# Small loads moved to ScalarE's queue, bias chains rearranged, four PSUM banks for the expert weights, tail fills at the counts, and 39 expert tiles in a gated attention and expert block

## The edit

- Eleven small loads move from SyncE's DMA queue to ScalarE's, in two groups with a semaphore each: six that the first pair needs, and five (bv, bo, the two gates, br) that are awaited at step 1. The loads of b1 and b2 move to ScalarE's queue too, behind them.
- The biases of q and k are split into parts in place, without the tile `add_part`, in the setup. The widened v bias and its matmuls go to steps 1 and 2, and the split of the output bias goes to step 2.
- b1 and b2 share one tile of five rows; their split is three VectorE operations, one in each of steps 4, 5 and 6, in place of six ahead of step NP + 3.
- Expert weights go through four PSUM banks (the two of `score_ps` and the two of `scoreT_ps`) from step NP + 2 on, 14 of the 16 blocks in the steps and two after the table's matmuls.
- ScalarE issues its four tail fills in step COUNTED + 1, ahead of that step's weight copies.
- 39 tiles are worked on, not 40.

```diff
+        W_LOOP = 2 * NE - 2
@@ run_tiles
-                        if is_turn(i + o):
+                        if is_turn(i + o) and TB * (i + o) + buf < NT - 1:
@@ weights_of
-            first = NP + 3
+            first = NP + 2
             steps = NP + LAST - first
-            return range(2 * NE * (n - first) // steps, 2 * NE * (n + 1 - first) // steps) \
-                if isinstance(n, int) and n >= first else ()
+            return range(W_LOOP * (n - first) // steps, W_LOOP * (n + 1 - first) // steps) if n >= first else ()
+        def weight_bank(w):
+            return (hid_ps[:, w % 2], scoreT_ps[:, (w % 2) * 512:(w % 2 + 1) * 512])[w // 2 % 2]
@@ scalar
+            early(pad8[:, :], pad)
+            early(bqk_raw[:, 0, :], bq.rearrange("(a b) -> a b", a=1).to_broadcast([P, E]))
+            early(bqk_raw[:, 1, :], bk.rearrange("(a b) -> a b", a=1).to_broadcast([P, E]))
+            early(wr_raw[:, :], Wr)
+            early(halfmask[0:T, :], amask)
+            early(halfmask[T:P, :], amask)
+            later(bv_col[:, :], bv.rearrange("(a b) -> a b", b=1))
+            later(bo_all[:, :], bo.rearrange("(a b) -> a b", a=1).to_broadcast([P, E]))
+            later(gates[:, 0:1], g_x.rearrange("(a b) -> a b", a=1).to_broadcast([P, 1]))
+            later(gates[:, 1:2], g_f.rearrange("(a b) -> a b", a=1).to_broadcast([P, 1]))
+            later(br_all[:, :], br.rearrange("(a b) -> a b", a=1).to_broadcast([P, NE]))
...
+            def clear_tails():
+                act.wait_ge(s("counts_int"), 1)
+                for e in range(1, NE, 2):
+                    n = act.value_load(counti[0:1, e:e + 1], min_val=0, max_val=e * REGION + B * T)
+                    act.dma_start(rows_dram[bass.ds(n, P), :], filler[:, :]).then_inc(s("fill"), 16)
             def work(n, phase):
+                if n == 1:
+                    act.wait_ge(s("ld_setup"), 16 * N_LATE)
+                    nc.scalar.activation(gates[:], gates[:], ACT.Tanh).then_inc(s("gates_set"), 1)
                 step(n, phase)
+                if n == COUNTED + 1:
+                    clear_tails()
                 for w in weights_of(n):
-                    act.wait_ge(s("ewT_done"), w + 1)
-                    dst, cols = (w1hi if w < NE else w2T), slice((w % NE) * F, (w % NE + 1) * F)
-                    nc.scalar.copy(dst[:, cols], hid_ps[:, w % 2]).then_inc(s("ew_hi"), 1)
+                    keep_weights(w)
@@ vector
+            def split(values, cols, name):
+                low = [add_rest[:, part, 0:cols.stop - cols.start] for part in range(2)]
+                v.tensor_copy(adds[:, cols], values).then_inc(s(name), 1)
+                dve.wait_ge(s(name), 1)
+                v.tensor_tensor(low[0], values, adds[:, cols], ALU.subtract).then_inc(s(name), 1)
+                dve.wait_ge(s(name), 2)
+                v.tensor_copy(adds[64:128, cols], low[0][64:128]).then_inc(s(name), 1)
+                v.tensor_copy(adds[32:64, cols], low[0][32:64]).then_inc(s(name), 1)
+                dve.wait_ge(s(name), 3)
+                v.tensor_tensor(low[1][64:128], low[0][64:128], adds[64:128, cols], ALU.subtract).then_inc(s(name), 1)
+                dve.wait_ge(s(name), 5)
+                v.tensor_copy(adds[64:128, cols], low[1][64:128]).then_inc(s(name), 1)
...
+            def expert_biases(part):
+                if part == 0:
+                    dve.wait_ge(s("ld_late"), 32)
+                    v.tensor_copy(bhl[0:FC + 1, :], brows[:]).then_inc(s("b_set"), 1)
+                if part == 1:
+                    dve.wait_ge(s("b_set"), 1)
+                    v.tensor_tensor(brest[:], brows[:], bhl[0:FC + 1, :], ALU.subtract).then_inc(s("b_set"), 1)
+                if part == 2:
+                    dve.wait_ge(s("b_set"), 2)
+                    v.tensor_copy(bhl[32:33 + FC, :], brest[:]).then_inc(s("b_set"), 1)
@@ tensor
+            def turn_weights(w):
+                if w == 0:
+                    pe.wait_ge(s("ld_ew"), 32)
+                    pe.wait_ge(s("score_set"), NP)
+                if w == 2:
+                    pe.wait_ge(s("prob_set"), NP)
+                if w >= 4:
+                    pe.wait_ge(s("ew_hi"), w - 3)
+                    pe.wait_ge(s("ew_lo"), min(w - 3, NE))
+                for c in range(FC):
+                    last = tr(weight_bank(w)[:, c * P:(c + 1) * P],
+                              (w1raw if w < NE else w2raw)[:, (w % NE) * FC + c, :], ident[:])
+                last.then_inc(s("ewT_done"), 1)
```

More of the change, by code:

```diff
@@ L96, in gated_block @@
         bo_all = sb("bo_all", [P, P])
-        add_rest = sb("add_rest", [P, 2, 3 * P])
-        add_part = sb("add_part", [P, 3, 3 * P], BF16)
+        add_rest = sb("add_rest", [P, 2, 2 * P])
         adds = sb("adds", [P, 3 * P], BF16)
@@ L120, in gated_block @@
         filler = sb("filler", [P, ROW_W])
[L121 to L127, removed]
+        brows = sb("brows", [FC + 1, NE * P])
+        brest = sb("brest", [FC + 1, NE * P])
+        bhl = sb("bhl", [33 + FC, NE * P], F16)
+        b1pick = sb("b1pick", [33 + FC, FC, P], F16)
+        b2pick = sb("b2pick", [33 + FC, P], F16)
         w1raw = sb("w1raw", [P, NE * FC, P])
@@ L260, in tile_of @@
             return t[:, p, :] if isinstance(p, int) else t[:, bass.ds(p, 1), :].rearrange("p a e -> p (a e)")
-        for name in ("ld_small ld_late ld_w ld_x0 ld_x ld_ew bias0 bias1 fill").split():
+        for name in ("ld_early ld_setup ld_late ld_w ld_x0 ld_x ld_ew bias0 bias1 fill").split():
             s(name)
         N_CONSTS = 11
-        N_SMALL = 11
+        N_EARLY, N_LATE = 6, 5
         for b in range(VB):
@@ L273, in _ @@
         def _(sp):
-            def small(dst, src):
-                sp.dma_start(dst, src).then_inc(s("ld_small"), 16)
             for n, w in enumerate((Wq, Wk, Wv, Wo)):
@@ L286, in _ @@
             load_context(0, 0)
[L287 to L297, removed]
             def load_bias(p, par):
@@ L349, in _ @@
                 load_tile(0, buf)
-            for turn in range(1, NT // TB):
-                for buf in range(TB):
-                    load_tile(turn, buf)
+            for k in range(TB, NT - 1):
+                load_tile(k // TB, k % TB)
             for buf in range(TB):
-                sp.wait_ge(s(f"outs{buf}"), 16 * (NT // TB))
+                sp.wait_ge(s(f"outs{buf}"), 16 * (NT // TB - (buf == TB - 1)))
         @block.gpsimd
@@ L465, in tile_constants @@
                                             ).then_inc(s("b1pick_set"), 1)
+                nc.gpsimd.memset(b2pick[:], 0.0).then_inc(s("b2pick_set"), 1)
+                for part in range(2):
+                    pool.wait_ge(s("b2pick_set"), part + 1)
+                    nc.gpsimd.affine_select(out=b2pick[:], in_=b2pick[:], compare_op=ALU.not_equal, fill=1.0,
+                                            base=-FC - 32 * part, pattern=[[0, P]], channel_multiplier=1
+                                            ).then_inc(s("b2pick_set"), 1)
                 nc.gpsimd.memset(pack[:], 0.0).then_inc(s("pack_set"), 1)
@@ L488, in put_tile, with early, later @@
                 ).then_inc(s(f"outs{buf}"), 16)
-            for nth in range(1, NT // TB + 1):
-                for buf in range(TB):
-                    put_tile(nth, buf)
+            for k in range(NT - 1):
+                put_tile(k // TB + 1, k % TB)
         @block.scalar
         def _(act):
+            def early(dst, src):
+                act.dma_start(dst, src).then_inc(s("ld_early"), 16)
+            def later(dst, src):
+                act.dma_start(dst, src).then_inc(s("ld_setup"), 16)
+            early(pad8[:, :], pad)
[9 more added lines that the diff above has]
+            later(br_all[:, :], br.rearrange("(a b) -> a b", a=1).to_broadcast([P, NE]))
+            act.dma_start(brows[0:FC, :].rearrange("c (e f) -> c e f", e=NE), b1.rearrange("e (c f) -> c e f", f=P)
+                          ).then_inc(s("ld_late"), 16)
+            act.dma_start(brows[FC:FC + 1, :], b2.rearrange("(a e) d -> a (e d)", a=1)).then_inc(s("ld_late"), 16)
             act.wait_ge(s("ident_set"), 1)
@@ L607, in step, with keep_weights @@
                     nc.scalar.copy(row_out[:, slot, W_ID:W_ID + 1].bitcast(I32), at(tok_id, p)).then_inc(s("id_set"), 1)
+            def keep_weights(w):
+                act.wait_ge(s("ewT_done"), w + 1)
+                dst, cols = (w1hi if w < NE else w2T), slice((w % NE) * F, (w % NE + 1) * F)
+                nc.scalar.copy(dst[:, cols], weight_bank(w)).then_inc(s("ew_hi"), 1)
+            def clear_tails():
[3 more added lines that the diff above has]
+                    act.dma_start(rows_dram[bass.ds(n, P), :], filler[:, :]).then_inc(s("fill"), 16)
             def work(n, phase):
+                if n == 1:
+                    act.wait_ge(s("ld_setup"), 16 * N_LATE)
+                    nc.scalar.activation(gates[:], gates[:], ACT.Tanh).then_inc(s("gates_set"), 1)
                 step(n, phase)
```

(87 more changed lines are left out.)

21 lines of the change are left out of this document (1 added, 20 removed).

## What the kernel has to compute

```python
# x: (64, 64, 128), ctx: (64, 64, 128), spatial bias: (64, 16, 64, 64), attn_mask: (64, 64)
q, k, v = heads(layernorm(x) @ Wq.T + bq), heads(ctx @ Wk.T + bk), heads(ctx @ Wv.T + bv)   # 16 heads of 8
scores = q @ k.T * D ** -0.5 + attn_mask
scores = where(pad, -inf, scores) + bias + bias
x = x + tanh(g_xattn) * (softmax(scores) @ v @ Wo.T + bo)
xf = layernorm(x)
expert = argmax(xf @ Wr.T + br)                       # 8 experts, the best one for each token
h = relu(xf @ W1[expert].T + b1[expert])              # 128 -> 512
x = x + tanh(g_ffn) * (h @ W2[expert].T + b2[expert]) # 512 -> 128
```

## Baseline

| | us |
|---|---|
| time, median of 3 runs | 387.46 (386.57 to 388.21) |
| the profiled execution's own time | 387.12 |
| its span | 385.3 |
| TensorE busy | 321.1 (83%) |
| VectorE busy | 243.1 (63%) |
| ScalarE busy | 230.5 (60%) |
| GpSimd busy | 213.6 (55%) |

### Its profile

The page is one execution under the profiler, slowest core; times in us unless marked ns, Lnnn a source line. Parts: engine busy times, 40 slices in busy tenths (PEclk is TensorE's granted clock), DMA queues, the critical chain, the costliest instruction groups (busy, mean ns, idle before and its releaser), DMA issues.

```text
span 385.3 us, 13581 instructions
## 1 busy us (share of the span) xinstructions
PE 321.1 (83%) x4552; PEld 262.4 (68%) x4552; DVE 243.1 (63%) x801; ACT 230.5 (60%) x676; POOL 213.6 (55%) x363
## 2 busy tenths in 40 slices
PE   1158968999999999999999987585399999999991
PEld 0046856878787878787878776374277777777771
DVE  5245635789899999999999897894133333333320
ACT  1035457899989899999999984464123333333330
POOL 7053655667878787878787876362024444443342
PEclk9999989999999999999999998859589999999997
DMA  2652795344353535352535230002212111122100
GB/s 72 148 194 50 236 321 139 90 100 118 94 121 90 129 81 137 77 138 74 137 72 141 65 78 9 18 22 67 58 30 63 49 52 51 50 64 55 51 22 0
DMA packets 85991, 34.31 MB, mean 89 GB/s; under 512 B 70125, under 2 KB 81943, under 8 KB 85926
## 3 DMA queue, kind: packets, MB, share of 16 engines
q1 hardware_dynamic: 83046, 28.84, 29.8%
q0 software_dynamic: 2304, 4.33, 3.3%
q10 hardware_dynamic: 576, 0.28, 0.3%
HBM read 28.48 MB, written 5.48 MB: 88 GB/s over the span
## 4 chain that ended last, share of the span: by engine, by line
PE 56%; ACT 12%; DVE 10%; issue 9%; POOL 5%; DMA 3%; SPq 2%; ACTq 1%; POOLq 0%; DVEq 0%
PE bank L1217 11%; PE scoreT_ps L1049 6%; PE bank L1099 4%; PE score_ps L1204 4%; PE bank L1088 4%; PE score_ps L1199 3%; PE bank L1020 3%; PE scoreT_ps L1051 3%; POOL bias_m L454 3%; PE score_ps L1206 2%; PE score_ps L1205 2%; ACT oU L510 2%; DVE negmax L771 2%; ACT arr L586 2%; ACT row_out L606 2%
## 5 line engine op out<-in xcount | busy, mean ns | idle before, releaser
L484 POOL DMA_INDIRECT out_dram<-ffn_tiles,tile_in x40 | 38.8, 970 | 75.8 <-DVE ffn_tiles L942 73.7
L454 POOL TENSOR_TENSOR bias_m<-bias_in,halfmask 128x1024 f32<-128x1024 f32 x32 | 75.4, 2357 | 3.5 <-DMA bias_in<-in_fside_Bx16xSxS_dram 3.5
L934 DVE TENSOR_TENSOR ffn_tiles<-bank,ffn_tiles 128x128 f16<-128x128 f32 x40 | 11.7, 292 | 66.2 <-ACT ffn_tiles L630 66.2
L1049 PE MATMUL scoreT_ps<-ident,score 128*128 128x128 f32 x256 | 50.5, 290 | 0.5 <-issue 0.4
L1051 PE MATMUL scoreT_ps<-maxT,pick 128*128 128x128 bf16 x256 | 48.2, 227 | 0.0
L1217 PE MATMUL bank<-w2T,ffn_tiles 128*128 x320 | 47.0, 291 | 0.0
L637 ACT ACTIVATE ffn_tiles<-score_ps 128x512 f32<-128x512 f32 x40 | 23.9, 597 | 35.5 <-PE score_ps L1206 35.5
L432 POOL DMA_INDIRECT routed_rows<-row_out,dest x32 | 33.8, 1057 | 20.3 <-issue 16.6
L750 DVE SCALAR_TENSOR_TENSOR score<-bias_m,score_ps 128x1024 f32<-128x1024 f32 x32 | 39.1, 1221 | 6.1 <-POOL bias_m L454 6.0
L1049 PEld LDWEIGHTS scoreT_ps<-ident,score 128*128 128x128 f32 x256 | 38.0, 148 | 4.8 <-issue 1.0
L1217 PEld LDWEIGHTS bank<-w2T,ffn_tiles 128*128 128x128 f32 x320 | 39.4, 194 | 2.7
(11 more groups left out here) (199 smaller groups left out, 874.1 us busy)
## 6 DMA issues: line engine op xcount, KB each, us to landing
bias_in<-in_fside_Bx16xSxS_dram SPq DMA_DIRECT2D x64, 256.0 KB, 3.8
tile_in<-routed_rows SPq DMA_DIRECT2D x40, 68.0 KB, 1.9
ctx_in<-in_ctx_dram SPq DMA_DIRECT2D x32, 64.0 KB, 3.3
w2raw<-in_L_ffn_W_dram SPq DMA_DIRECT2D x1, 2048.0 KB, 16.5
out_dram<-ffn_tiles,tile_in POOLq DMA_INDIRECT x40, 2.2
routed_rows<-row_out,dest POOLq DMA_INDIRECT x32, 3.0
routed_rows<-filler SPq DMA_DIRECT2D x5, 68.0 KB, 1.6
routed_rows<-filler ACTq DMA_DIRECT2D x4, 68.0 KB, 1.6
```

The lines of the kernel that those rows point to most:

```text
L454: nc.gpsimd.tensor_tensor(bias_m[:, b], bias_in[:, b], halfmask[:, :].rearrange("p (a s) -> p a s", a=1).to_broadcast([P, H, T]), ALU.add) ...
L484: nc.gpsimd.indirect_dma_start(out=out_rows, out_offset=bass.IndirectOffsetOnAxis(ap=tile_in[:, buf, W_ID:W_ID + 1].bitcast(U32), axis=0), ...
L1049: mm(o, score[:, b, 2 * r:2 * r + 2, :].rearrange("p h s -> p (h s)"), ident[:], is_transpose=True, start=True, stop=False, skip_group_che ...
```

## Timing with the edit

Faster: a run takes 2.7% less time than it did.

| | us |
|---|---|
| before, median | 387.17 (386.57 to 388.21, 4 runs) |
| after, median | 376.55 (375.40 to 378.31, 4 runs) |
| ratio after / before | 0.9727, 95% interval 0.9681 to 0.9772 |
| the profiled execution's own time | 375.40 |
| its span | 373.7 |

The kernel is 2.7% faster, 10.6 us by the medians. Ratios leave out executions that ran in a slower state; there was one, in the second experiment, so that its ratio and its medians differ.

The account below looks back on a forecast made before the run. Bound by small loads at the start, a VectorE, ScalarE and TensorE chain in the middle, TensorE at the end. Gains 8 + 3.4 + 3.5 + 1.5 + 2.45 = 18.9 us give 368.6, stated as 369 us, between 363.5 and 375.

Parts of the forecast that it names:

- First projection 11 us sooner: Start: with small loads on ScalarE's queue and a shorter chain, the first bias matmul runs near 13.5 us, 11 us sooner.
- 8 us of it kept, then 1.5 lost to the bias split: Start: 8 us counted after step 2's moved work and possible load limits; split operations in steps 4 to 6 cost 1.5.
- 4.9 us of bias split off the chain: Expert biases: six VectorE operations, 4.9 us, leave the chain; replacements in steps 4 to 6 cost 1.5, so 3.4 gained.
- 1.5 us from four banks: Drain: four banks and eight steps instead of seven for the expert weights take off perhaps 1.5 us more of waiting.
- 3.5 us from the fills: Drain: ScalarE's tail fills, issued at the counts, land some 3.5 us earlier; four weight copies behind them hide under the transfer.
- 2.45 us for the tile: Tiles: one tile costs 2.45 us and one goes, so 2.45 us gained.

Follow-up runs that it names:

- the second experiment: The kernel before with four banks, weights from step NP + 2, fills at the counts and 39 tiles; 386.65 us against 388.07, ratio 0.9899.

## Review

### Why the forecast missed

**Main cause of the measured outcome.** The kernel became faster because its first projection runs 10.7 us sooner: the small loads no longer queue behind the weights and the first context tile on SyncE, and the bias chain behind them is shorter. Of this lead 5.8 us are left at the last score, after 2.8 us paid for the split of the expert biases in the first steps; that the emptying no longer holds that split gives about as much back. One tile fewer adds 2.45 us. The four banks and the early fills together add next to nothing. With the loads and bias chains alone, and the old emptying and 40 tiles, the kernel took 380.54 us against 388.07, and its first expert tile was transposed 9.0 us ahead of the kernel before; in the whole change it is 9.1 us ahead. Of these 9.0 us, 6.0 were there at the last score, and 3.0 came from the step in the emptying that no longer held the bias split. With the other half alone (four banks for the weights, early fills, 39 tiles) it took 386.65 against 388.07, and its first tile was 0.6 us ahead. The two halves together took 10.6 us off, those alone 7.5 and 1.4 (by ratios 8.3 and 3.9).

- *First projection 11 us sooner.* Right: its bias matmul moved from 24.23 to 13.57 us. The forecast added it up from loads landed near 10 us and a chain of 3.5 us behind them. In the traces the wait for the mask ended at 15.07 before, and the last wait for a load ends at 8.79 now; the work behind it fell from 9.2 us to 4.8. So 6.3 us are the loads' and 4.4 the chain's. The last wait is no longer for a small load but for the first rows of x, which landed 6.1 us after issue, 2.7 before; the last of the attention weights landed 5.8 us after issue, 1.8 before.
- *8 us of it kept, then 1.5 lost to the bias split.* 7.0 us were kept at the first score: the moved chain of the output bias holds VectorE from 22.02 to 24.26, 2.2 us, near the 2.5 forecast, and another 1.2 us went in step 1, where the split of the q and k biases stood ahead of the next pair's statistics. At the last score 5.8 us were left, where 6.5 were forecast. With the three operations taken out of steps 4 to 6, the stretch from the first to the last score took 199.1 us; with them, 201.9. They cost 2.8 us, not 1.5. The forecast had VectorE nearly full there; it was busy 5.8 of the 10 us from 45 to 55 and 9.0 of the next 10, but each of the operations stands right ahead of a score in its order. One reason shows in the timeline of the changed kernel: the subtraction of 5 x 1024 took 1.75 us, and 1.21 in the kernel that has it in the emptying, and next to it GpSimd's small addition took 1.17, and 0.19 in that kernel.

```profile
52.88 2.36 POOL L436 TENSOR_TENSOR bias_m<-bias_in,halfmask 128x1024 f32<-128x1024 f32 x1 [1.57 <-DMA bias_in<-in_fside_Bx16xSxS_dram]
55.19 1.17 POOL L392 TENSOR_TENSOR row<-row,eps 128x2 f32<-128x2 f32 x1
```

```profile
54.56 1.75 DVE L761 TENSOR_TENSOR brest<-brows,bhl 5x1024 f32<-5x1024 f32 x1
```

  VectorE's row starts inside GpSimd's first and ends at 56.31, GpSimd's second starts at 55.19 and ends at 56.36: they end together. The page "SBUF — State Buffer" of the Trainium skill says, under "Who interferes with whom", that a VectorE instruction with two inputs in SBUF contends with a GpSimd instruction that reads SBUF. These rows agree: each is longer than it is by itself, by 0.5 and 1.0 us, while the other runs.
  The new tile `b2pick` put 1.0 us of GpSimd work (38.78 to 39.83) in step 3 too, where ScalarE sat idle for 5.8 us behind GpSimd's constants. It was overlooked.
- *4.9 us of bias split off the chain.* Mis-sized. The chain of waits shows 4.9 us on VectorE, but other work ran beside it: with the split gone, a chain over TensorE and ScalarE held the step at 3.86 us in place of 7.12, so 3.3 were gained. With the first weight block moved ahead of it too the step took 4.75, a gain of 2.4. Set against the 2.8 lost in steps 4 to 6, moving and shortening the bias split gave about nothing, where 3.4 was forecast.
- *1.5 us from four banks.* This step failed; the forecast had no row for it. With the second half of the change alone, the stretch from the choice of pair 27 to the last one fell from 10.95 to 9.44 us, the 1.5 forecast, but the step ahead of it rose from 7.12 to 8.72, so that the emptying took as long as before (28.37 and 28.25 us). And behind the counts, which the forecast did not look at, the four banks cost more than 3 us. From the counts to the first transposed tile it takes 15.08 us with four banks and the fills last, and 11.85 with two banks and the fills last, as in the kernel before (11.83). Six weight blocks (of four transposes each) in place of five are then left at the counts, and TensorE turns them at half clock: over the first 4 us behind the counts the granted clock is 0.50 to 0.53 in all six traces with four banks, and 1.00 in both with two. What lowered the clock was not tried.
- *3.5 us from the fills.* This step failed with the one before. In the changed kernel it is 12.18 us from the counts to the first transposed tile, 0.35 more than before, where the forecast needed 8.3. Against the fills last, with the same four banks, the early fills give 2.9 us (15.08 to 12.18), and 4.3 us of time by the ratios: near their 3.5, but it only makes good what the banks cost. Two things kept them from more. They are issued 2.4 us behind the counts, not at once, since ScalarE first copies two weight blocks (10 and 11), which TensorE turns in 1.97 us (eight transposes at half clock, 1.06 at full). So the first tile load is issued 8.35 us behind the counts, 9.63 before. And the fills push ScalarE's last weight copies to 261.75; TensorE waits for these before it reads its five words of the expert table, and that takes until 265.49, 1.7 us after the first tile is ready. With the words read early this gap was 0.14 us and the interval 10.64; with the fills ahead of the two blocks as well, it was 9.75, held by SyncE's own fills.
- *2.45 us for the tile.* Right: a tile takes 2.45 us, and the lead grows from 9.15 at the 39th tile to 11.60 at the end, where the last one is left out.

In the traces the sum is 5.76 kept from the start, 3.72 in the emptying, 0.35 lost at the hand-over and 2.45 for the tile, 11.6 us of span. The forecast had 6.5 kept from the start, 6.4 in the emptying (4.9 and 1.5), 3.5 at the hand-over and 2.45 for the tile, so most of what is missing is missing in the emptying (2.7) and at the hand-over (3.9). The four runs ranged over 2.9 us, and the medians differ by 10.6.

### What to carry to other kernels

A stretch on the chain of waits is worth only what it exceeds the next chain by; look at what else ran beside it before counting it whole. A rearrangement that removes waits in one stretch can cost more in the next: here the four banks have to be judged behind the counts too. When an operation is issued earlier on an in-order engine, write down what it is now ahead of and who waits for that: here the fills delayed weight copies, and those a row of register loads on TensorE that had been hidden. Work moved out of an idle-looking setup into the pipeline's first steps is paid there, and more than its own length where GpSimd reads SBUF at the same time.

### What the runs showed of the hardware

The emptying differs by more from one execution to another than by most parts of the change, and the granted clock differs with it. Up to the last choice the changed kernel and the one with the fills first have the same instructions, but from the last score to the last choice they took 24.53 and 28.93 us. Windows of the changed kernel:

```profile
237.00:240.00 3.00, 1.86 (x40) 1.40 (x40) 1.92 (x11) 1.12 (x4) 1.61 (x5) 1.00 0.01 3
240.00:243.00 3.00, 1.97 (x18) 1.67 (x17) 1.93 (x13) 2.21 (x8) 0.89 (x4) 1.00 0.07 23
243.00:246.00 3.00, 2.04 (x20) 1.98 (x20) 2.90 (x15) 2.34 (x8) 2.25 (x6) 1.00 0.03 12
```

and of the one with the fills first:

```profile
237.00:240.00 3.00, 2.28 (x42) 2.07 (x39) 1.44 (x10) 1.30 (x3) 0.43 (x3) 0.50 0.00 0
240.00:243.00 3.00, 2.05 (x16) 1.43 (x8) 0.94 (x3) 0.86 (x2) 1.64 (x3) 0.50 0.05 17
243.00:246.00 3.00, 2.45 (x14) 2.11 (x13) 1.31 (x10) 1.10 (x5) 0.00 (x0) 0.50 0.03 9
```

The column behind the busy times is the granted clock: 1.00 (2.4 GHz) in one, 0.50 (1.2 GHz) in the other. TensorE is busy for 1.86 to 2.45 of the 3 us in all six windows, and the same instructions ran at one level in one execution and at the other in the other. The page "TensorE: Matmul & The Clock Gate" of the Trainium skill says, under "What's actually happening", that the number of slow matmuls at the start of one kernel differs from run to run; these traces agree, for a stretch later in a kernel. In such stretches, a part of a change is better read from intervals between two marks in the trace than from the time.

Two queues that issue at once did not load faster. From 3 to 4 and from 4 to 5 us the DMA engines moved 133 and 278 GB/s before, with SyncE's queue alone, and 71 and 65 GB/s after, with SyncE and ScalarE both issuing, while the last attention weight landed 5.8 us after its issue, 1.8 before. Which of the small loads does it was not tried.

VectorE's 128 x 128 addition that widens bv took 0.29 us in the setup of the kernel before and 1.94 us in step 1 after, with GpSimd's 2.35 us addition of the mask under way beside it.
